# A fused attention and mixture-of-experts block: expert tiles ahead of the shared expert, with two tile tables

## The chip, the cores and the metric

The kernel runs on one core of a Trainium2 chip. The metric is the device time of one launch in microseconds, the median of the runs. Engines are named as in the profile: PE (matrix), ACT (scalar), DVE (vector), POOL (GpSimd), SP (the queue that issues plain DMAs).

## The reference

One transformer block over 16 sequences of 512 tokens with 128 channels, all in float32.

```python
x = x + linear_attention(layernorm(x))       # elu+1 features, causal, 128-token chunks; Wq Wk Wv Wo, biases
y = layernorm(x)                             # 8192 tokens
scores = softmax(y @ gate_w.T)               # 8 experts
idx = top_k(scores + gate_b, 2); w = scores[idx]
h = (y @ w1[e].T + b1[e]) * (y @ w3[e].T + b3[e])          # 128 -> 256, for each chosen expert e
a = swiglu(h)                                # even columns: gate, odd: linear, limit 7
routed = sum over the two e of w_e * (a @ w2[e].T + b2[e])
x = x + routed + shared_expert(y)            # the same block with weights of its own, for every token
```

## The kernel before

The work is cut into 16 batches (`NB`) of 512 tokens. Every engine has an instruction stream written out by hand, with semaphores between them, so order and waits are those of the code.

*Attention, loop over batches i.* PE projects batch i (`project`: k into bank 1, q into bank 2, v into bank 3), places batch i-3 in the experts' regions (`place`, small matmuls that count tokens, bank 7), multiplies the scores of batch i-1 with v (`numerator`, banks 4 and 5), turns the second norm of batch i-2 (`turn_yn`, bank 6), turns the first norm of batch i+1 (`turn_xn`, bank 6 too, so it waits until ACT has copied the turned second norm out: `ynT_ready`), then `scores(i)` and the gate's `logits(i-2)` (bank 7). DVE goes in the same rhythm: `route_choice(i-3)` (softmax, top 2, the row `chosen` that `place` waits for), `features(i)`, `route_place(i-3)` (each token's slot), `residual(i-1)`, norm statistics, `diagonal(i)`, `rsqrt`, `route_logits(i-2)`.

*Dispatch.* A token's normed row, its result's row number and its weight form a row of 130 numbers. POOL sends each batch's rows to the tensor `disp` with eight indirect DMAs (`send`), into the region of the chosen expert. When all 16 batches are placed, DVE's `table()` works out for each of 39 tiles (`NT`) of 512 rows which expert and which rows it has; SP writes padding behind each region (8 DMAs, each after loading its address from `tab_pad`) and loads tiles (`tokens_in`) and their expert's weights (`weights_in`).

*Expert stage, loop over 55 units.* The list `units` holds 7 shared batches (`LEAD`), 39 tiles, then 9 shared batches. For unit u PE does four `up` matmuls (banks 0 to 3), turns the next unit's tile in between (`turn_tile`), and `down(u-1)`. DVE does `gate(u)`, `take_rows(u-2)`, `linear(u)`, `activate(u)`. `take_rows` of a tile adds the bias and multiplies with the weights into one of three `o_sb` buffers, after the scatter three tiles earlier has landed; it raises `rows_done`. POOL scatters a tile's rows to the tensor `res` (`scatter`, four indirect DMAs per tile, row numbers read from the loaded tile). SP asks for the weights of tile j (four buffers) when `rows_done` shows tile j-4, and for the tokens of tile j (eight buffers) when tile j-8 is scattered.

*End.* When all scatters have landed, SP loads each batch's two result rows per token (`results_in`, four buffers in the arena of the attention stage). POOL adds batches 0 to 4 (`EARLY`), two adds each; DVE adds batches 5 to 15 (`add_choice`, two adds each) after its last `take_rows`; SP stores each batch.

Of the kernel before, what the change touches and what calls it, by code (L numbers as in the profile page):

```python
# [35 lines left out]
LEAD = 7  # L36

EARLY = 5


def block_kernel(nc, x_in, w_up, w_down, attn_w, cols, rows, gate_w, b2rows, out):
# [16 lines left out]
    res = nc.dram_tensor("res", [DUMP + (NR + NS) * TOK, D], F32, kind="Internal").ap()  # L58
    wpack = nc.dram_tensor("wpack", [P, NE, W_ALL], F32, kind="Internal").ap()
    res_b = res[0:DUMP].rearrange("(b c p k) d -> b p c k d", c=CH, p=P, k=TOP_K)  # L60


    units = ([("s", n) for n in range(LEAD)] + [("t", j) for j in range(NT)] + [("s", n) for n in range(LEAD, NB)])
    NU = len(units)

    with ExitStack() as ctx:
# [38 lines left out]
        back = [arena[:, 2 * i * TOK:2 * (i + 1) * TOK].rearrange("p (c k d) -> p c k d", k=TOP_K, d=D) for i in range(4)]  # L105
# [17 lines left out]
        region0 = sb("region0", [1, NG])  # L123
        count = sb("count", [1, NR])
# [21 lines left out]
        pad = xg_all  # L146
        xg = [xg_all[:, i] for i in range(8)]
        xT = [sb(f"xT{i}", [P, TOK]) for i in range(2)]
# [5 lines left out]
        o_sb = [sb(f"o_sb{i}", [P, CH, D]) for i in range(3)]  # L154
# [19 lines left out]
        tab_step, pad_tab, tile_tab, padded, spare_ids, spared, pad_zero, pad_ids = sem("tab_step"), sem("pad_tab"), sem("tile_tab"), sem("padded"), sem("spare_ids"), sem("spared"), sem("pad_zero"), sem("pad_ids")  # L174
# [6 lines left out]
        scattered = [sem(f"scattered{i}") for i in range(3)]  # L181
        back_in = [sem(f"back_in{i}") for i in range(4)]
# [6 lines left out]
        def tiles_before(u):  # L189

            return min(max(u - LEAD, 0), NT)

        def unit_of(j):
            return LEAD + j

        def unit_of_batch(n):
            return n if n < LEAD else n + NT

# [4 lines left out]
        def scattered_in(j):  # L203
            return 16 * CH * (j // 3 + 1)
# [8 lines left out]
        def _(sp):  # L213
# [23 lines left out]
            for n in range(NB):  # L237
                second_copy(n)
                if n == 3:
                    sp.wait_ge(spare_ids, 1)  # L240
                    sp.dma_start(disp[NR * REGION:].rearrange("(s p c) d -> p s c d", p=P, c=CH),
                                 pad[:, 0:NS]).then_inc(spared, 16)

            sp.wait_ge(pad_ids, 1)
            sp.wait_ge(pad_tab, 1)
            for e in range(NR):
                r = sp.value_load(tab_pad[0:1, e:e + 1], min_val=0, max_val=NR * REGION - TOK)
# [805 lines left out]
```

## Time and profile before

| | us |
|---|---|
| median of 3 runs (532.1 to 534.39) | 532.81 |
| profiled execution, its own time | 529.21 |
| its span in the trace | 527.5 |
| busy: PE / DVE / POOL / ACT | 454.0 / 410.2 / 303.9 / 272.3 |

The profiled execution is another launch than the three timed ones; 1.7 us of its time lie outside the span. Busy shares are means over stages with different limits: attention to about 200 us, the handover to 235, shared and expert units to 504, the end to 527.5.

### The profile page before, as it was taken

The page shows a single profiled execution, that of the slowest core. Times are in us where ns is not written, and L with a number is a line of the kernel's source. Part 1 is how long each engine was busy: PE and PEld are TensorE (multiplying, and loading weights), DVE is VectorE, ACT ScalarE, POOL GpSimd, SP SyncE. Part 2 cuts the span into 40 slices and gives each one's busy share as a digit, 9 for nine tenths or more (in the row PEclk, how much of TensorE's full clock was granted, in tenths as well). Part 3 has the DMA queues.
Part 4 walks back from the last instruction along what each step waited for, and adds up shares of the span by engine and source line. Part 5 has one row for each costly group of instructions (what it writes and reads, how often), then busy time and mean ns, then how long its engine had stood idle before and what let it go on. Part 6 is the DMA issues. An engine that isn't in the chain of part 4 may idle for free.

```text
span 527.5 us, 8037 instructions
## 1 busy us (share of the span) xinstructions
PE 454.0 (86%) x2178; PEld 291.3 (55%) x2178; DVE 410.2 (78%) x1331; ACT 272.3 (52%) x537; POOL 303.9 (58%) x333
## 2 busy tenths in 40 slices
PE   1799998999999897659999999999999999999910
PEld 1467776776777685335556555555555555545400
DVE  4356878888888774867779998987887879797975
ACT  3467777777777752513445555554545454433400
POOL 4000666666666767471027777777777777775600
PEclk9899999999999996979999999999999999999975
DMA  8950126222222222166115666655656565115969
GB/s 238 310 89 20 57 78 217 67 69 69 67 67 70 84 68 74 48 216 209 49 39 177 197 200 184 183 167 161 188 173 183 167 185 163 70 55 175 274 200 323
DMA packets 61630, 74.24 MB, mean 141 GB/s; under 512 B 8528, under 2 KB 43728, under 8 KB 61584
## 3 DMA queue, kind: packets, MB, share of 16 engines
q1 hardware_dynamic: 52496, 54.95, 36.3%
q0 software_dynamic: 9088, 18.76, 9.9%
q8 instruction: 18, 0.29, 0.2%
q14 instruction: 28, 0.23, 0.2%
HBM read 42.56 MB, written 30.42 MB: 138 GB/s over the span
## 4 chain that ended last, share of the span: by engine, by line
PE 45%; POOL 27%; issue 11%; DVE 10%; DMA 3%; ACT 3%; SPq 2%; DVEq 0%; ACTq 0%
POOL res L766 27%; PE bank L870 8%; PE bank L944 7%; PE bank L902 6%; PE bank L837 4%; PE bank L886 3%; PE bank L878 3%; PE bank L963 3%; PE bank L881 3%; PE bank L841 2%; PE bank L929 2%; PE bank L865 2%; ACT ynT L374 1%; DMA arena<-res 1%; DVE gate_act L617 1%
## 5 line engine op out<-in xcount | busy, mean ns | idle before, releaser
L766 POOL DMA_INDIRECT res<-o_sb,xg_all x156 | 156.8, 1005 | 80.5 <-issue 47.0
L760 POOL DMA_INDIRECT disp<-ynb,slot x128 | 124.4, 972 | 105.9 <-DVE slot L569 71.2
L944 PE MATMUL bank<-xT,wt 128*128 128x512 f32 x312 | 148.1, 598 | 6.7 <-DMA wt<-wpack 6.5
L944 PEld LDWEIGHTS bank<-xT,wt 128*128 128x128 f32 x312 | 53.2, 190 | 46.9 <-issue 35.4
L944 PE MATMUL bank<-ynT,shared_w 128*128 128x512 f32 x128 | 59.7, 605 | 0.9 <-DVE lin L626 0.9
L963 PEld LDWEIGHTS bank<-wt,act 128*128 128x128 f32 x312 | 41.0, 191 | 18.7 <-issue 17.4
L637 DVE SCALAR_TENSOR_TENSOR act<-lin,glu 128x512 f32<-128x512 f32 x55 | 41.0, 745 | 1.9
L648 DVE TENSOR_TENSOR o_sb<-bank,wt 128x512 f32<-128x512 f32 x39 | 26.8, 686 | 18.9 <-DMA res<-o_sb,xg_all 18.5
L963 PE MATMUL bank<-wt,act 128*128 128x128 f32 x312 | 41.1, 275 | 0.0
L404 ACT ACTIVATE glu<-gate_act 128x512 f32<-128x512 f32 x55 | 34.2, 622 | 10.3 <-DVE gate_act L620 10.3
L902 PE MATMUL bank<-arena 128*128 128x128 f32 (+2 forms) x224 | 38.8, 326 | 0.0
L944 PEld LDWEIGHTS bank<-ynT,shared_w 128*128 128x128 f32 x128 | 23.5, 197 | 23.5 <-issue 21.5
L398 ACT ACTIVATE xT<-bank 128x512 f32<-128x512 f32 x39 | 23.3, 597 | 20.8 <-PE bank L837 20.8
L870 PE MATMUL bank<-v,a_off 128*128 128x129 f32 x192 | 32.4, 293 | 0.0
L902 PEld LDWEIGHTS bank<-arena 128*128 128x128 f32 x224 | 29.8, 198 | 4.4 <-issue 0.3
L837 PEld LDWEIGHTS bank<-ident,xg_all 128*128 128x128 f32 x156 | 19.5, 141 | 20.6 <-issue 20.6
L390 ACT ACTIVATE h31g<-bank,wt 128x512 f32<-128x512 f32 x20 | 13.7, 687 | 31.8 <-PE bank L944 28.1
L390 ACT ACTIVATE h30g<-bank,wt 128x512 f32<-128x512 f32 x19 | 13.1, 688 | 31.4 <-PE bank L944 25.1
L651 DVE TENSOR_TENSOR o_sb<-o_sb,xg_all 128x512 f32<-128x512 f32 x39 | 27.0, 693 | 1.3
L620 DVE TENSOR_SCALAR gate_act<-gate_act 128x512 f32<-128x512 f32 x55 | 26.4, 481 | 1.9
L629 DVE TENSOR_SCALAR lin<-lin 128x512 f32<-128x512 f32 x55 | 26.4, 480 | 1.9
L870 PEld LDWEIGHTS bank<-v,a_off 128*128 128x128 f32 x192 | 26.5, 200 | 2.2 <-issue 0.2
(151 smaller groups left out, 833.4 us busy)
## 6 DMA issues: line engine op xcount, KB each, us to landing
wt<-wpack SPq DMA_DIRECT2D x39, 386.0 KB, 3.4
xg_all<-disp SPq DMA_DIRECT2D x39, 260.0 KB, 2.9
arena<-res SPq DMA_DIRECT2D x16, 512.0 KB, 5.9
acc<-in_x SPq DMA_DIRECT2D x16, 256.0 KB, 5.4
ynb<-ynb SPq DMA_DIRECT2D x16, 256.0 KB, 2.6
out<-acc SPq DMA_DIRECT2D x16, 256.0 KB, 5.8
res<-o_sb,xg_all POOLq DMA_INDIRECT x156
wpack<-in_w_up SPq DMA_DIRECT2D x1, 2304.0 KB, 13.1
```

Source lines behind the costliest of these rows:

```text
L390: act_e.activation(h3[u % 2][half][:], bank[2 * half][:], ACT.Identity, bias=bias_of(u, 2 * half)).then_inc(h3_copied, 1)
L404: act_e.activation(glu[u % 2][:], gate_act[u % 2][:], ACT.Gelu_apprx_sigmoid).then_inc(glu_ready, 1)
L637: dve.scalar_tensor_tensor(act[r][:], lin[r][:], 1.0, glu[r][:], ALU.add, ALU.mult).then_inc(act_ready, 1)
L648: dve.tensor_tensor(o_sb[i % 3][:], got, wt[i % 4][:, W_B2:W_BIAS].unsqueeze(1).to_broadcast([P, CH, D]), ALU.add).then_inc(biased, 1)
L651: dve.tensor_tensor(o_sb[i % 3][:], o_sb[i % 3][:], xg[i % 8][:, :, D + 1:].to_broadcast([P, CH, D]), ALU.mult).then_inc(rows_done, 1)
L760: pool.indirect_dma_start(out=disp, out_offset=bass.IndirectOffsetOnAxis(ap=slot[:, n, k, c:c + 1], axis=0), in_=ynb[b][:, k, c], in_offse ...
L766: pool.indirect_dma_start(out=res, out_offset=bass.IndirectOffsetOnAxis(ap=xg[j % 8][:, c, D:D + 1].bitcast(U32), axis=0), in_=o_sb[j % 3] ...
L837: i = pe.transpose(dst[:, c * P:(c + 1) * P], src(c), ident[:])
L870: i = pe.matmul(dst, w, v1[n % 2][:, s], start=False, stop=(c % 2 == 1 and s == c))
L902: return pe.matmul(dst, kf[:, s * P:(s + 1) * P], qf[:, t * P:(t + width) * P], start=True, stop=True)
L944: pe.matmul(bank[k][:], w[:, k * P:(k + 1) * P], x, start=True, stop=True).then_inc(up_mm, 1)
L963: m = pe.matmul(bank[4 + r][:, c * D:(c + 1) * D], act[r][:, c * P:(c + 1) * P], w[:, W_DOWN:W_DOWN + D], start=(kind == "t"), stop=(kind ...
```

## The change

- The list of units is now 39 tiles, then all 16 shared batches.
- There are two tables. `table(0)` runs in the attention loop, after batch 11 is placed, and gives 12 tiles (`FULL`) that are certainly full by then; `table(1)` runs after batch 15 and gives the other 27. The first tiles are loaded when batches 9 to 11 are sent. Padding is kept in the new tensor `pad` and copied from there, after the weights of tiles 4 and 5 are asked for.
- The second norm is turned in bank 3 (that of v) for batches 0 to 13, so `turn_xn` no longer waits for its copy; `turn_yn(n)` waits for v of batch n+2 instead. Early tiles are turned in bank 6 alone.
- After the last scores, the routing of batches 14 and 15 is put ahead of other work, and tiles 0 and 1 stand where shared units 0 and 1 stood.
- `o_sb` has nine buffers (`NO`). `take_rows` copies a tile's row numbers to `ids_of`, from which the scatter reads; SP asks for tokens when `rows_done` shows tile j-8.
- POOL adds nine batches (`EARLY`), DVE seven; results have eight buffers (four more in the space of the tiles).

```diff
-LEAD = 7
-EARLY = 5
+HELD = 4
+FULL = 12
+ONE_BANK = 8
+EARLY = 9
+NO = 9
...
-    units = ([("s", n) for n in range(LEAD)] + [("t", j) for j in range(NT)] + [("s", n) for n in range(LEAD, NB)])
+    units = [("t", j) for j in range(NT)] + [("s", n) for n in range(NB)]
...
+        def xT_bank(j):
+            return bank[6 if j < ONE_BANK else 6 + j % 2]
+        def yn_bank(n):
+            return bank[3 if n < NB - 2 else 6]
...
             def tokens_in(j):
                 if j >= 8:
-                    sp.wait_ge(scattered[(j - 8) % 3], scattered_in(j - 8))
+                    sp.wait_ge(rows_done, unit_of(j - 8) + 1)
...
             sp.wait_ge(w_packed, 64)
             sp.wait_ge(tile_tab, 1)
-            for j in range(4):
+            weights_in(0)
+            for n in range(NB - HELD - 3, NB - HELD):
+                sp.wait_ge(sent[n % 3], sent_in(n))
+            sp.wait_ge(pad_kept, 16)
+            for j in range(3):
+                tokens_in(j)
+                weights_in(j + 1)
+            for j in range(3, 8):
+                tokens_in(j)
+            second_copy(NB - 2)
+            second_copy(NB - 1)
+            for j in range(4, 6):
                 weights_in(j)
+            sp.wait_ge(pad_tab, 1)
+            for e in range(NR):
+                r = sp.value_load(tab_pad[0:1, e:e + 1], min_val=0, max_val=NR * REGION - TOK)
+                sp.dma_start(disp[bass.ds(r, TOK)], pad[e * TOK:(e + 1) * TOK]).then_inc(padded, 16)
+            for j in range(6, 8):
+                weights_in(j)
+            for j in range(8, FULL):
+                tokens_in(j)
+                weights_in(j)
+            sp.wait_ge(tile_tab, 2)
...
-            def table():
-                filled = base[NB % 2][0:1, :]
+            def table(part):
+                filled = base[(NB - HELD * (1 - part)) % 2][0:1, :]
...
-                    if i >= 3:
-                        dve.wait_ge(scattered[i % 3], scattered_in(i - 3))
+                    if i >= NO:
+                        dve.wait_ge(scattered[i % NO], scattered_in(i - NO))
+                    dve.tensor_copy(ids_of[:, i % 16], xg[i % 8][:, :, D].bitcast(U32))
...
                 if i >= 2:
                     route_logits(i - 2)
+                if i == NB - HELD + 2:
+                    table(0)
...
             def turn_xn(n):
                 pe.wait_ge(xn_ready, n + 1)
-                if n >= 3:
-                    pe.wait_ge(ynT_ready, n - 2)
...
             def turn_yn(n):
                 pe.wait_ge(yn_ready, n + 1)
-                pe.wait_ge(xnT_ready, min(n + 3, NB))
+                if n < NB - 2:
+                    pe.wait_ge(v_ready, n + 3)
...
```

What stands where, in three places. PE, from the second norm of batch 14 (`ynb2`) on, before: rows of the last numerator, the first two shared units (`ynT,shared_w`) and the routing matmuls (`gate_sb`, `chosen`) between them.

```order
L837 MATMUL bank6<-ident,ynb2 128x128 x4
...
L870 MATMUL bank5<-v1_1,a_diag 128x129
L944 MATMUL bank0<-ynT,shared_w 128x512
L944 MATMUL bank1<-ynT,shared_w 128x512
L929 MATMUL bank7<-gate_sb,ynT 128x8 x4
L944 MATMUL bank2<-ynT,shared_w 128x512
L944 MATMUL bank3<-ynT,shared_w 128x512
L944 MATMUL bank0<-ynT,shared_w 128x512
L895 MATMUL bank7<-chosen,before_bf 128x40
...
L963 MATMUL bank4<-shared_w,act0 128x128 x4
```

The same place now; `xg_all` is a loaded tile, `xT0,wt0` its turned rows and its weights.

```order
L897 MATMUL bank6<-ident,ynb2 128x128 x4
...
L993 MATMUL bank7<-gate_sb,ynT 128x8 x4
...
L928 MATMUL bank5<-v1_1,a_diag 128x129
L897 MATMUL bank6<-ident,xg_all 128x128 x4
L1008 MATMUL bank0<-xT0,wt0 128x512
L1008 MATMUL bank1<-xT0,wt0 128x512
L954 MATMUL bank7<-chosen,before_bf 128x40
...
L1008 MATMUL bank2<-xT0,wt0 128x512
L1008 MATMUL bank3<-xT0,wt0 128x512
L897 MATMUL bank6<-ident,ynb0 128x128 x4
L993 MATMUL bank7<-gate_sb,ynT 128x8 x4
```

The logits of batch 14 moved in front of the second half of the numerator, the placing of batch 14 in front of the third `up`, and the turning of a tile stands ahead of each unit. DVE at the end of the routing, before: the table ends just ahead of `activate(0)` (`act0`).

```order
L601 TENSOR_REDUCE tile_row<-reached_step 1x39
L603 SCALAR_TENSOR_TENSOR tab_row<-tile_no,tile_row 1x39
L637 SCALAR_TENSOR_TENSOR act0<-lin0,glu0 128x512
L626 SCALAR_TENSOR_TENSOR lin1<-bank3,col,h31l 128x512
L629 TENSOR_SCALAR lin1<-lin1 128x512
L637 SCALAR_TENSOR_TENSOR act1<-lin1,glu1 128x512
L617 SCALAR_TENSOR_TENSOR gate_act0<-bank1,col,h30g 128x512
```

Now `act0` stands ahead of the last placing and of the second table (27 columns), which is followed by `linear(1)`, `activate(1)` and `gate(2)`.

```order
L692 SCALAR_TENSOR_TENSOR act0<-lin0,glu0 128x512
L672 SCALAR_TENSOR_TENSOR gate_act1<-bank1,wt1,h31g 128x512
...
L605 TENSOR_REDUCE slot<-r_sel 128x8
...
L649 SCALAR_TENSOR_TENSOR tab_row<-tile_no,tile_row 1x27
L681 SCALAR_TENSOR_TENSOR lin1<-bank3,wt1,h31l 128x512
L684 TENSOR_SCALAR lin1<-lin1 128x512
L692 SCALAR_TENSOR_TENSOR act1<-lin1,glu1 128x512
L672 SCALAR_TENSOR_TENSOR gate_act0<-bank1,wt2,h30g 128x512
```

PE's first `down` thus no longer has the table ahead of it. SP's queue around the padding, before: padding (`tab_pad`, `disp`), then weights.

```order
L247 TENSOR_LOAD tab_pad
...
L248 DMA disp<-xg_all 128x520
L253 TENSOR_LOAD tab_e
...
L254 DMA wt0<-wpack 128x772
```

Now the weights of tiles 4 and 5 (`wt0`, `wt1` for the second time) stand ahead of the eight paddings, those of tiles 6 and 7 (`wt2`, `wt3`) behind them.

```order
L271 DMA wt0<-wpack 128x772
...
L271 DMA wt1<-wpack 128x772
L297 TENSOR_LOAD tab_pad
...
L298 DMA disp<-pad 16x4160
...
L270 TENSOR_LOAD tab_e
...
L271 DMA wt2<-wpack 128x772
```

The padding moved from a place ahead of all weights to one between the sixth and the seventh tile's.

## Rows read from the trace of the kernel before

**Rows 1.** The page: span.

```profile
span 527.5 us, 8037 instructions
```

**Rows 2.** Busy time by stage: stretch, us, then each engine, clock, DMA.

```profile
260.60:345.00 84.40, 84.40 (x356) 49.56 (x355) 74.29 (x120) 44.15 (x71) 54.98 (x55) 1.00 0.52 157
345.00:452.60 107.60, 100.94 (x407) 58.12 (x406) 89.25 (x146) 51.17 (x81) 82.59 (x83) 1.00 0.59 172
```

**Rows 3.** Waits, whole run: total us, times, longest.

```profile
DVE o_sb L648 <- DMA res<-o_sb,xg_all: 18.5, 18, 2.7
...
PE bank L837 <- ACT ynT L374: 10.1, 13, 0.8
...
DVE r_max L518 <- PE bank L929: 5.1, 14, 0.7
```

**Rows 4.** Timeline of one attention iteration: start, us, instruction, [idle before].

```profile
141.83 0.19 DVE L518 TENSOR_REDUCE r_max<-bank 128x4 f32<-128x32 f32 x1 [0.31 <-PE bank L929]
...
144.78 0.18 DVE L548 TENSOR_TENSOR chosen<-onehot 128x32 bf16<-128x32 bf16 x1
...
146.63 0.59 ACT L351 ACTIVATE v<-bank 128x512 f32<-128x512 f32 x1
...
149.84 0.63 PE L837 MATMUL bank<-ident,arena 128*128 128x128 f32 x4 [0.78 <-ACT ynT L374]
```

**Rows 5.** Timeline of the handover.

```profile
225.17 0.17 DVE L578 CAST tab_pad<-base 1x8 int32<-1x8 f32 x1
...
229.20 0.19 DVE L603 SCALAR_TENSOR_TENSOR tab_row<-tile_no,tile_row 1x39 int32<-1x39 f32 x1
...
230.13 0.76 PE L841 MATMUL bank<-bias_hl,pair 33*128 33x512 f32 x1 [5.70 <-DVE act L637]
...
235.54 0.75 DVE L617 SCALAR_TENSOR_TENSOR gate_act<-bank,col,h30g 128x512 f32<-128x512 f32 x1 [3.70 <-ACT h30g L390]
```

**Rows 6.** Busy time and granted clock in two stretches of the handover.

```profile
198.00:210.00 12.00, 8.07 (x36) 6.57 (x36) 4.97 (x35) 3.40 (x10) 9.33 (x11) 0.58 0.23 73
...
227.00:235.50 8.50, 5.37 (x14) 3.40 (x15) 4.63 (x12) 0.68 (x1) 6.39 (x7) 0.60 0.72 265
```

**Rows 7.** Gates of tiles on DVE: two neighbours; then odd tiles, first and last.

```profile
289.80 0.75 DVE L617 SCALAR_TENSOR_TENSOR gate_act<-bank,wt,h31g 128x512 f32<-128x512 f32 x1 [0.38 <-PE bank L944]
...
294.57 0.75 DVE L617 SCALAR_TENSOR_TENSOR gate_act<-bank,wt,h30g 128x512 f32<-128x512 f32 x1 [0.36 <-PE bank L944]
...
L617 DVE SCALAR_TENSOR_TENSOR gate_act<-bank,wt,h31g x20: 737/750/752, 260.6 to 452.6; 128x512 f32<-128x512 f32 x20
```

**Rows 8.** POOL: the last send; all scatters (ns min/median/max, first and last start).

```profile
239.33 0.97 POOL L760 DMA_INDIRECT disp<-ynb,slot  x1 [0.30 <-issue]
...
L766 POOL DMA_INDIRECT res<-o_sb,xg_all x156: 963/967/1488, 273.6 to 476.6; - x156
```

**Rows 9.** SP's queue: eight paddings; landing of line L254, the weights.

```profile
226.42 9.00 SPq L248 DMA_DIRECT2D disp<-xg_all  x8
...
DMA to landing us min/median/max: 3.1/3.4/4.8
```

**Rows 10.** Timeline of the end: gates of shared units, adds on POOL and DVE.

```profile
477.41 0.75 DVE L617 SCALAR_TENSOR_TENSOR gate_act<-bank,col,h30g 128x512 f32<-128x512 f32 x1 [1.28 <-PE bank L944]
...
482.36 0.75 DVE L617 SCALAR_TENSOR_TENSOR gate_act<-bank,col,h31g 128x512 f32<-128x512 f32 x1 [1.28 <-PE bank L944]
...
487.02 1.33 POOL L777 TENSOR_TENSOR acc<-acc,arena 128x512 f32<-128x512 f32 x1
...
494.54 0.74 DVE L617 SCALAR_TENSOR_TENSOR gate_act<-bank,col,h31g 128x512 f32<-128x512 f32 x1
...
498.39 0.75 DVE L617 SCALAR_TENSOR_TENSOR gate_act<-bank,col,h30g 128x512 f32<-128x512 f32 x1
...
504.33 5.40 DVE L660 TENSOR_TENSOR acc<-acc,arena 128x512 f32<-128x512 f32 x8
...
523.31 1.42 DVE L660 TENSOR_TENSOR acc<-acc,arena 128x512 f32<-128x512 f32 x2 [0.69 <-DMA arena<-res]
```

More of the change, by code:

```diff
@@ L145, in block_kernel @@
         xg_all = sb("xg_all", [P, 8, CH, ROW])
-        pad = xg_all
         xg = [xg_all[:, i] for i in range(8)]
+        xg_flat = xg_all[:].rearrange("p j c d -> p (j c d)")
+        back = back_low + [xg_flat[:, 2 * i * TOK:2 * (i + 1) * TOK].rearrange("p (c k d) -> p c k d", k=TOP_K, d=D) for i in range(4)]
+        ids_of = sb("ids_of", [P, 16, CH], U32)
         xT = [sb(f"xT{i}", [P, TOK]) for i in range(2)]
@@ L153, in block_kernel @@
         act = [sb(f"act{i}", [P, TOK]) for i in range(2)]
-        o_sb = [sb(f"o_sb{i}", [P, CH, D]) for i in range(3)]
+        o_sb = [sb(f"o_sb{i}", [P, CH, D]) for i in range(NO)]
         bank = [ctx.enter_context(nc.psum_tensor(f"bank{k}", [P, TOK], F32)) for k in range(8)]
@@ L235, in second_copy @@
                 sp.dma_start(ynb[b][:, 1, :, 0:D], ynb[b][:, 0, :, 0:D]).then_inc(copied[b], 16)
-            for n in range(NB):
+            for n in range(NB - 2):
                 second_copy(n)
@@ L432, in _ @@
             to_ynT(NB - 1)
-            copy_h3(1, 0)
             route_exp(NB - 1)
             gelu(0)
-            copy_h3(1, 1)
-            gelu(1)
-            for u in range(2, NU):
+            to_xT(1)
+            for u in range(1, NU):
                 copy_h3(u, 0)
-                if u + 1 < NU and units[u + 1][0] == "t":
+                if u + 1 < NT:
                     to_xT(u + 1)
@@ L581, in table @@
+                dve.scalar_tensor_tensor(count[:], filled, 0.0 if part else -float(TOK - 1), region0[:, 0:NR], ALU.add,
+                                         ALU.subtract).then_inc(tab_step, 1)
+                dve.wait_ge(tab_step, done + 1)
                 dve.tensor_tensor(full[:], across(count[:], [1, NR, NB]), fills[:], ALU.is_gt).then_inc(tab_step, 1)
-                dve.wait_ge(tab_step, 2)
+                dve.wait_ge(tab_step, done + 2)
                 dve.reduce_sum(tiles[:], full[:], AX_X).then_inc(tab_step, 1)
-                dve.wait_ge(tab_step, 3)
+                dve.wait_ge(tab_step, done + 3)
@@ L590, in table @@
-                dve.scalar_tensor_tensor(start[:], first[:], -float(TOK), region0[:], ALU.mult, ALU.add)
-                dve.tensor_tensor(reached[:], across(tile_no[:], [1, NT, NG]), first[:].unsqueeze(1).to_broadcast([1, NT, NG]),
-                                  ALU.is_ge).then_inc(tab_step, 1)
-                dve.wait_ge(tab_step, 6)
+                dve.wait_ge(tab_step, done + 5)
+                dve.scalar_tensor_tensor(start[:], first[:], -float(TOK), regions[:], ALU.mult, ALU.add)
@@ new lines, in table @@
+                if part == 0:
+                    dve.tensor_tensor(upto[:], first[:, 0:NR], tiles[:], ALU.add)
+                    dve.tensor_scalar(below[:], first[:, 0:NR], float(FULL), None, ALU.min).then_inc(tab_step, 1)
+                    dve.wait_ge(tab_step, 10)
+                    dve.scalar_tensor_tensor(taken[:], upto[:], float(FULL), below[:], ALU.min, ALU.subtract).then_inc(tab_step, 1)
+                    dve.wait_ge(tab_step, 11)
+                    dve.scalar_tensor_tensor(region1[:, 0:NR], taken[:], float(TOK), region0[:, 0:NR], ALU.mult, ALU.add)
@@ L708, in _ @@
             rsqrt(NB + 2)
[L709 removed]
+            route_place(NB - 2)
             gate(0)
[L711 removed]
             linear(0)
[L713 removed]
             route_logits(NB - 1)
+            route_choice(NB - 1)
+            activate(0)
             gate(1)
[L716 removed]
             route_place(NB - 1)
[L718 to L719 removed]
+            table(1)
             linear(1)
```

201 lines of the change are left out of this document (111 added, 90 removed).

## Prediction

> **What bounds the kernel now.** I read the busy time by stage first, then the waits of the whole run, then the timeline at each seam. The span of 527.5 us [rows 1] is a chain of four parts, each with another limit.
>
> *Attention* goes at some 11.5 us per batch. PE is nearly dense; its one wait per iteration is 0.78 us for ACT's copy of the turned second norm, before the first norm is turned into the same bank [rows 4], 10.1 us in 13 waits [rows 3]. DVE is close behind: in an iteration it waits 0.31 us for PE's logits at `r_max` [rows 4], 5.1 us in 14 waits [rows 3].
>
> *Handover.* After the last scores everything hangs on DVE's small routing operations and the table. The table runs from 225.17 to 229.39 [rows 5]. PE's first `down` waits 5.70 us for `activate(0)` behind it; only then come the `up` matmuls of unit 2, whose gate starts at 235.54 [rows 5]. PE's granted clock is 0.58 and 0.60 of full in two stretches here [rows 6]: the lower level, 1.2 GHz, for most of each.
>
> *Units.* Up to 345 PE is busy 84.40 of 84.40 us; from 345 to 452.6 it lacks 6.7 us [rows 2]. The tile pitch is 4.77 us where PE bounds it (294.57 less 289.80 [rows 7]). Over all 39 tiles it is 192.0/38 = 5.05 (260.6 to 452.6, 20 odd gates standing for 39 [rows 7]). The difference is the scatter: 156 starts in 203.0 us, 1.31 each [rows 8], 5.24 per tile. DVE waits 18.5 us in 18 tiles for one of the three `o_sb` [rows 3].
>
> *End.* The last gate starts at 498.39, the adds on DVE at 504.33, the last ends at 524.73 [rows 10], and 2.8 us later the span is over [rows 1]: 29.1 us from the last gate.
>
> **The change, part by part.**
>
> *Turning in the bank of v.* It takes away PE's 0.78 us in 13 iterations, at most 10.1 us. I don't take it all: behind it stands DVE, where `residual` to `route_choice` leads to `chosen`, which PE's `place` needs. The only slack that this loop shows is the 0.31 us at `r_max`. So about 0.3 per iteration: -4 us; bounds 0 and -10.1. The added wait (v of batch n+2 copied, before `turn_yn(n)`) costs nothing as long as ACT is on time. The copy ends at 147.22; the turn of the first norm starts at 149.84, and with its 0.78 of wait and 0.6 for four equal matmuls of the second norm ahead of it, the turn in question starts at 148.4 [rows 4], 1.2 us after the copy. `turn_xn`, the scores and the logits stand behind it on PE.
>
> *table(0)* stands on DVE ahead of batch 12's choice, which PE's `place(12)` waits for, so it is on the path. The table took 4.2 us [rows 5]. With 12 columns in place of 39 I take off about 1.2 and add 0.6 for four more 8-wide operations (0.17 for such a one [rows 5]): 3.6, less 0.2 of slack: +3.4. Bounds: 2 and 4.8.
>
> *Handover, from place(13) to gate(2).* The same chain of small operations remains. Turning tile 0, its copy and two `up` matmuls now stand ahead of `place(14)`, two gates and a `linear` ahead of the last choice: I go along DVE's order operation by operation, and the last table ends 1.2 us later against its start of the chain. But what follows is shorter: PE has done `up(2,0)` and `up(2,1)` while the table ran, so gate(2) follows `linear(1)` and `activate(1)` directly, 1.9 us after the table instead of 6.1 (235.54 less 229.39 [rows 5]): -4.2. So gate(2) starts at 235.54 - 4 + 3.4 + 1.2 - 4.2 = 231.9. Bounds: 230 if PE stays at 2.4 GHz, 236 if it is at 1.2 GHz in two more places.
>
> *Early loads.* Tile 0 is wanted at about 211. Batch 11's sends end four batches before the last (240.3 [rows 8]); at eight sends of 0.97 and 0.30 [rows 8], 10.2 us per batch, that is 199. Its tokens have 12 us; hidden. `second_copy(14)` now stands behind eight loads on SP, and POOL's third group of batch 14 behind it; by the same count that group goes out at 225 (240.3 less 12 sends), over 15 us after the loads. Nothing is charged.
>
> *Padding ahead of weights 6 and 7.* Here a wait is added. SP asks for weights 5 when tile 1 is done (gate(2) + 7.1, by DVE's order from gate(2) at 4.5 us per unit), then issues eight paddings at 1.12 us each (9.00/8 [rows 9]), and only then asks for weights 6: issued at about +18.3, landed 3.4 us later [rows 9], +21.7. PE wants them at about +16.8. So PE stands 4.9 us; behind SP's padding wait the weights 7 and tokens 8, which are not late. Bounds: 3 (paddings issued in 0.9 us each) and 8 (landing at the longest, 4.8 [rows 9], and behind the paddings in the rings). After such an idle time PE runs at 1.2 GHz for a while, as after 227 [rows 6]: +2, bounds 0 and 4.
>
> *Units.* Nine `o_sb` end the wait for scatters. The sends end about 236, the scatters then take 39 x 5.24 = 204 us, to 441; PE's rows are ready in time for each, and at the last tile PE is some four tiles ahead, less than nine. So PE bounds all tiles: 4.77 us. The copy to `ids_of` costs DVE 0.17 us (a small cast [rows 5]) out of 0.36 to 0.38 idle [rows 7]: hidden; at 0.5 it would be +5 us in all. Shared units go at 4.95 (482.36 less 477.41 [rows 10]).
>
> *Adds on POOL.* 18 adds at 1.33 [rows 10], some 24 us, beside the shared units, from about 446. They slow DVE: from 482.36 to 494.54 two units took 12.2 us, the next 3.85 [rows 10]; from 477.41 to 498.39 four units took 21.0 instead of 19.8, so 14 us of POOL adds cost 1.2. For 24 us: +2.5, bounds 1 and 5. In exchange DVE's tail has 14 adds instead of 22, and all their data landed: 14 x 0.675 (5.40/8 [rows 10]) = 9.5 us instead of 20.4.
>
> POOL's add takes 1.33 us against 0.675 on DVE [rows 10]. The Trainium skill (GPSIMD Engine Reference, "8. Key points") says that elementwise work is about twice as fast on VectorE, and that the two share their SBUF interfaces, so it speaks for leaving these adds on DVE. By that rule the eight adds would stay in the tail, 5.4 us, and save the 1.3 us more of contention; by the rows POOL's time there is idle time, and the move is worth 4 us. I go by the rows.
>
> *Sum.* gate(2) at 231.9. Then 36 tile pitches of 4.77 (171.7), 16 shared of 4.95 (79.2), 4.9 + 2 for the weights, 2.5 of contention: the last gate at 492.2, against 498.39. From there 6.0 to the adds as before, 9.5, and 2.8: 510.5. Against 527.5 that is -17.0: -3.6 to gate(2), -2.6 in the units, -10.8 in the end. With the 1.7 us outside the span the profiled execution would take 512.2 instead of 529.21; the runs' median stands 3.6 above that one before, so I put the median at 516.
>
> **The rivals.** A difference under 0.5% (2.7 us) can't be told from none.
> - *Attention gains all of PE's wait* (10.1 instead of 4): 510. For it: PE is the engine that waits on the chain. Against it: DVE's 0.31 is all the slack that it shows. Chance 0.12.
> - *The paddings don't hold the weights* (issued faster, or tile 2 done later than I think): 509. For it: the new copies have 16 long rows instead of 128 short ones. Against it: the address load before each is the same. Chance 0.13.
> - *Weights pace the tile stage; slower than before.* Weights of tile j are asked for when tile j-4 is done, about 5.2 us before PE wants them; issue 1.1 and landing 3.4 leave 0.7, and the copy to `ids_of` takes 0.17 of it. From a landing of 3.9 on, each 0.1 us costs 36 x 0.1 = 3.6 us; at 4.4 all the gain of 17 is gone, and at 4.8, the longest seen [rows 9], it is 548. Against it: with the same weights, tokens and scatters in flight up to 345 PE had no idle time [rows 2]. Chance 0.06.
> - *The early tiles don't come early.* If tile 0's rows land only when the second table's would, PE starts tiles when it now starts unit 2, and the 3.6 us to gate(2) turn into a loss of some 8: 528, no change. For it: SP must wait for sends of batch 11, whose POOL queue also holds for the spare rows in iteration 5. Against it: the 12 us of slack above. Chance 0.05.
>
> **How the numbers follow.** Forecast 0.64, with its own range 509 to 523 (handover, stall and contention at their bounds, half of them together). The two better cases have 0.25; both together give 503. The two worse ones have 0.11. The range 503 to 527 leaves out most of the slower rival and the extremes of handover and clock, under 0.2. Faster by over 0.5% (below 530.1): all but the slower rival and half of the late-tile one, with a little for what I don't see: 0.87; within 0.5%: 0.07; slower: 0.06.
>
> **What would show it.** In the changed trace: attention's pitch 11.2 to 11.3 with no wait of PE on ACT's copy at `turn_xn`; a PE wait of about 3.3 us at `place(12)`; gate(2) near 232; one PE wait of 4 to 6 us for weights at the first matmul of tile 6; tile gates 4.77 apart from there on and no DVE wait for `o_sb`; scatters over by about 441; POOL adds from about 446 to 470 with DVE units of 5.7 to 6 us beside them; 14 DVE adds without waits at the end, some 18 us from the last gate to the end of the span. Wrong it would be if tile gates stand wider apart than 4.9, if the clock stays at 1.2 GHz in more than two stretches of the handover, or if attention's pitch comes down to 10.8.

## The result, and the profile after

The changed kernel takes 515.47 us (median of 4 runs, 514.62 to 515.75) against 533.6 us before (4 runs, 532.1 to 537.08; the 532.81 stated ahead is the median of three of them): a ratio of 0.967, 95% interval 0.9629 to 0.971. The profiled execution took 515.41 us. The whole fell about as predicted, but the parts have other shares in it.

The page (span, and the granted clock of PE in 40 slices of 12.8 us, in tenths):

```profile
span 513.7 us, 8094 instructions
PEclk9999999999999997779979999999999999999995
```

The span is 13.8 us below that of [rows 1]; 17.0 were predicted. Slices 16 to 18 and 21 (193 to 231 and 257 to 270) are not at full clock.

Attention: a turn and two projections of PE, 22.43 us for two iterations, and, over the whole run, PE's waits for `chosen` and for weights (us, times, longest):

```profile
146.22 0.60 PE L897 MATMUL bank<-ident,ynb 128*128 128x128 f32 x4
146.66 0.60 PE L897 MATMUL bank<-ident,arena 128*128 128x128 f32 x4
150.29 1.10 PE L935 MATMUL bank<-arena,attn_sb 128*128 128x512 f32 x2
...
172.72 1.10 PE L935 MATMUL bank<-arena,attn_sb 128*128 128x512 f32 x2
```

```profile
PE bank L954 <- DVE chosen L584: 10.6, 14, 3.9
PE bank L1008 <- DMA wt<-wpack: 8.6, 2, 7.8
```

The pitch is 11.21 us. PE's 0.78 us between the two turns [rows 4] is gone; in its place PE waits some 0.3 us in every iteration at `place`. What paces attention now is a ring through both engines. Rows of one round:

```profile
146.42 0.17 DVE L543 RECIPROCAL rden<-bank 128x2 f32<-128x2 f32 x1 [0.75 <-PE bank L928]
150.82 0.17 DVE L522 SCALAR_TENSOR_TENSOR shift<-mv,rstd 128x8 f32<-128x8 f32 x1
150.90 0.18 DVE L554 TENSOR_REDUCE r_max<-bank 128x4 f32<-128x32 f32 x1
153.84 0.17 DVE L584 TENSOR_TENSOR chosen<-onehot 128x32 bf16<-128x32 bf16 x1
154.07 0.19 PE L954 MATMUL bank<-chosen,before_bf 128*128 128x40 bf16 x1 [0.31 <-DVE chosen L584]
```

From the residual (`rden`) to `chosen` DVE works for 7.6 us, in which it waits 0.29 us for ACT; PE then does `place` and the numerator, 3.6 us, for which the next residual waits (it stands at 157.65). DVE's wait for the logits at `r_max` [rows 4] is gone: DVE has the longer part of the ring, and the rest of PE's work has the 0.3 us as slack.

Handover: timeline of DVE and PE (start, us, instruction, idle before).

```profile
187.34 0.16 DVE L649 SCALAR_TENSOR_TENSOR tab_row<-tile_no,tile_row 1x12 int32<-1x12 f32 x1
190.42 0.19 PE L954 MATMUL bank<-chosen,before_bf 128*128 128x40 bf16 x1 [3.17 <-DVE chosen L584]
202.85 0.21 PE L954 MATMUL bank<-chosen,before_bf 128*128 128x40 bf16 x1 [3.93 <-DVE chosen L584]
205.99 1.72 PE L993 MATMUL bank<-gate_sb,ynT 128*128 128x8 f32 x8
223.17 3.75 PE L1008 MATMUL bank<-xT,wt 128*128 128x512 f32 x4 [2.75 <-issue]
232.65 0.17 DVE L649 SCALAR_TENSOR_TENSOR tab_row<-tile_no,tile_row 1x27 int32<-1x27 f32 x1
234.59 0.74 DVE L672 SCALAR_TENSOR_TENSOR gate_act<-bank,wt,h30g 128x512 f32<-128x512 f32 x1
235.72 0.16 DVE L703 COPY ids_of<-xg_all 128x4 uint32<-128x4 uint32 x1
```

Gate(2) stands at 234.59, 1.8 us behind the end of the table (1.9 predicted), yet only 0.95 us earlier than before [rows 5]; 231.9 was predicted. The granted clock in three stretches points to the cause, which e7 tests: behind each long wait PE runs at the lower level, 1.2 GHz, for most of what follows; before the change there were two such stretches [rows 6] (columns: stretch, us, busy time of PE, PEld, DVE, ACT, POOL, clock, DMA).

```profile
190.00:196.00 6.00, 5.58 (x34) 4.99 (x35) 2.90 (x13) 0.03 (x1) 2.73 (x3) 0.72 0.73 212
203.00:211.00 8.00, 8.00 (x38) 7.19 (x37) 3.37 (x26) 0.83 (x2) 5.23 (x6) 0.50 0.64 212
220.00:228.00 8.00, 5.25 (x18) 2.80 (x17) 4.06 (x23) 3.50 (x6) 5.55 (x6) 0.62 0.18 58
```

Weights and tiles: SP's queue at the paddings, PE at tile 6, a window of the tile stage, all scatters.

```profile
238.03 4.71 SPq L271 DMA_DIRECT2D wt<-wpack  x2
243.51 9.70 SPq L298 DMA_DIRECT2D disp<-pad  x8
253.98 1.46 SPq L271 DMA_DIRECT2D wt<-wpack  x2
...
259.05 3.78 PE L1008 MATMUL bank<-xT,wt 128*128 128x512 f32 x4 [7.77 <-DMA wt<-wpack]
```

```profile
262.00:415.80 153.80, 153.80 (x642) 90.29 (x642) 141.99 (x257) 79.66 (x128) 115.54 (x114) 1.00 0.61 181
```

```profile
L825 POOL DMA_INDIRECT res<-o_sb,ids_of x156: 963/967/1488, 239.6 to 448.5; - x156
```

One stall of 7.77 us for weights (PE's other wait for weights, 0.83 us at tile 4, stands ahead of the paddings), then 1.9 us more for four `up` matmuls at the lower clock (3.78 where the same four took 1.88 at tile 5), and from 262 on PE never stops until the last tile: the 18.5 us of DVE waits for `o_sb` [rows 3] are gone. The last scatter starts at 448.5, 33 us behind the last tile's gate (415.8), and only the loads of the results wait for it. They are later than predicted: scatters over by 441 and POOL's adds from 446 to 470 were forecast; the scatters start 1.35 us apart instead of 1.31 and from 239.6 instead of 236, and the adds run from 455.0 to 481.2.

End: two DVE units, one beside POOL's adds and one behind them, and the tail.

```profile
480.04 1.47 DVE L684 TENSOR_SCALAR lin<-lin 128x512 f32<-128x512 f32 x1
484.65 0.43 DVE L684 TENSOR_SCALAR lin<-lin 128x512 f32<-128x512 f32 x1
495.63 0.75 DVE L672 SCALAR_TENSOR_TENSOR gate_act<-bank,col,h30g 128x512 f32<-128x512 f32 x1 [1.15 <-PE bank L1008]
501.58 4.06 DVE L716 TENSOR_TENSOR acc<-acc,arena 128x512 f32<-128x512 f32 x6
505.56 5.39 DVE L716 TENSOR_TENSOR acc<-acc,xg_all 128x512 f32<-128x512 f32 x8
```

From the last gate to the end it is 18.1 us (29.1 before [rows 1, 10]; 18.3 predicted).

### The profile page after: what moved, and what is told of

Its sections match the earlier page's. It is cut to its first block, busy times and chain, and to the rows that moved or that the text cites. A ratio compares the mean times of both kernels' runs of the same rounds, so it can differ in the third digit from the quotient of the medians.

```text
span 513.7 us, 8094 instructions
## 1 busy us (share of the span) xinstructions
PE 458.0 (89%) x2178; PEld 295.6 (58%) x2178; DVE 414.3 (81%) x1382; ACT 267.7 (52%) x537; POOL 319.8 (62%) x341
## 4 chain that ended last, share of the span: by engine, by line
PE 59%; DVE 29%; issue 6%; SPq 2%; ACT 2%; DMA 2%; DVEq 0%; ACTq 0%
PE bank L1008 31%; PE bank L928 9%; PE bank L1031 8%; PE bank L897 4%; DVE acc L547 4%; DVE stats L498 3%; PE bank L923 2%; DVE a_diag L536 2%; DVE mv L503 2%; DVE r_idx L574 2%; DVE lin L684 1%; PE bank L901 1%; DVE gate_act L672 1%; DVE acc L716 1%; DVE r_top L570 1%
## 5 line engine op out<-in xcount | busy, mean ns | idle before, releaser
L825 POOL DMA_INDIRECT res<-o_sb,ids_of x156 | 156.8, 1005 | 53.3 <-issue 47.2
L819 POOL DMA_INDIRECT disp<-ynb,slot x128 | 128.5, 1004 | 97.1 <-DVE slot L605 61.8
L1008 PE MATMUL bank<-xT,wt 128*128 128x512 f32 x312 | 151.4, 609 | 12.1 <-DMA wt<-wpack 8.6
L1008 PEld LDWEIGHTS bank<-xT,wt 128*128 128x128 f32 x312 | 54.5, 195 | 52.2 <-issue 42.1
L1008 PE MATMUL bank<-ynT,shared_w 128*128 128x512 f32 x128 | 57.6, 592 | 0.0
L692 DVE SCALAR_TENSOR_TENSOR act<-lin,glu 128x512 f32<-128x512 f32 x55 | 43.0, 781 | 1.9
L684 DVE TENSOR_SCALAR lin<-lin 128x512 f32<-128x512 f32 x55 | 29.1, 529 | 1.9
L675 DVE TENSOR_SCALAR gate_act<-gate_act 128x512 f32<-128x512 f32 x55 | 27.8, 505 | 1.9
L928 PE MATMUL bank<-v,a_diag 128*128 128x129 f32 x128 | 28.0, 302 | 0.0
```

The source lines that it names most:

```text
L675: dve.tensor_scalar(gate_act[r][:], gate_act[r][:], LIMIT, None, ALU.min).then_inc(ga_ready, 1)
L684: dve.tensor_scalar(lin[r][:], lin[r][:], LIMIT, -LIMIT, ALU.min, ALU.max).then_inc(lin_ready, 1)
L692: dve.scalar_tensor_tensor(act[r][:], lin[r][:], 1.0, glu[r][:], ALU.add, ALU.mult).then_inc(act_ready, 1)
L819: pool.indirect_dma_start(out=disp, out_offset=bass.IndirectOffsetOnAxis(ap=slot[:, n, k, c:c + 1], axis=0), in_=ynb[b][:, k, c], in_offse ...
L825: pool.indirect_dma_start(out=res, out_offset=bass.IndirectOffsetOnAxis(ap=ids_of[:, j % 16, c:c + 1], axis=0), in_=o_sb[j % NO][:, c], in ...
L928: i = pe.matmul(dst, w, v1[n % 2][:, s], start=False, stop=(c % 2 == 1 and s == c))
```

## The experiments

All are edits of the changed kernel; each ratio is to the kernel before, run beside the edit. Its median was 532.3 to 534.7 us in the four groups of runs, so medians of different groups can differ by some 2 us from that alone. The profiled executions differ by up to 2.1 us in their first 30 us, where the code is all but the same (last section), so the table counts from one row, the q projection of batch 1 (27.84 before, 29.14 after; e10's expectation counts from the row ahead of it, the k projection at 28.28, the third in all, which gives its 485.4). Differences of rows in us: to the last q projection (attention), from there to gate(2) (handover), between gates of units, from the last gate to the end of the span, and the sum.

```
                     median  ratio, 95% interval      attn.  handov. 2-6    6-12   12-38   38-54  tail   sum
before               (533.6) 1                        161.15 46.55   gates 2 to 54: 262.85        29.11  499.66
after                515.47  0.967  .9629 to .971     155.58 49.87   28.34  28.70  124.15  79.85  18.07  484.56
e1_pads_spread       509.83  0.9568 .9519 to .9617    155.43 49.89   19.39  32.02  125.59  80.61  18.08  481.01
e2_pads_later        517.71  0.9722 .9674 to .977     155.56 49.89   19.41  40.66  123.91  80.37  18.08  487.88
e3_old_turn          524.18  0.9845 .9796 to .9894    161.17 50.58   28.10  29.13  126.86  80.44  18.10  494.38
e4_three_osb         522.26  0.9805 .9757 to .9854    155.37 49.96   28.25  29.45  130.00  80.79  18.02  491.84
e5_early5            516.81  0.9697 .9665 to .973     155.46 49.87   27.82  28.93  125.25  78.32  23.37  489.02
e6_table_late        512.69  0.9614 .9579 to .965     155.42 48.61   27.56  29.69  124.17  79.96  18.04  483.45
e7_filler            510.98  0.9603 .957 to .9636     155.42 45.92   27.55  29.26  123.92  79.34  18.05  479.46
e8_early13           511.95  0.9607 .957 to .9643     155.54 49.88   27.74  28.96  123.91  82.29  13.46  481.78
e9_pads_two          507.28  0.9488 .9435 to .9542    155.44 49.87   19.51  30.15  124.32  80.12  18.01  477.42
e10_all              498.26  0.9311 .9253 to .9369    155.44 43.81   19.16  30.28  125.27  83.10  12.68  469.74
e11_all_table_early  498.06  0.9333 .9275 to .9391    155.52 43.84   18.74  30.72  123.92  81.81  13.55  468.10
```

**The paddings.** e1: one after each load of weights (shortened; `pad_out(e)` issues one padding).

```diff
-            for j in range(4, 6): weights_in(j)
-            sp.wait_ge(pad_tab, 1)
-            for e in range(NR): ...          # eight paddings
-            for j in range(6, 8): weights_in(j)
-            for j in range(8, FULL): tokens_in(j); weights_in(j)
+            for j in range(4, FULL):
+                if j >= 8: tokens_in(j)
+                weights_in(j)
+                if j == 4: sp.wait_ge(pad_tab, 1)
+                pad_out(j - 4)               # one padding
```

> One padding is issued after each of the weights of tiles 4 to 11, in place of eight in a row ahead of the weights of tile 6. Theory (the block of paddings on SP's queue, 9.7 us, is what keeps weights 6 back): PE's wait of 7.8 us at the first up of tile 6 and the 1.9 us at the lower clock behind it go; a single padding of 1.2 us keeps each weights load back by little, so at most 1 us of waits is left in all. Span 504 to 506, time about 506, ratio to the kernel before 0.949. Rival A: weights 6 come late for another reason (tile 2 done too late, or landing slowed by other transfers), then the wait stays and the time stays at 515. Rival B: the padding rows now land so late that tokens 12 wait for them, then a wait of some us at the turning of tile 12 appears and the gain is less than half.

The stall at tile 6 is gone: gates 2 to 6 take 19.39 us, 8.95 less. But the sum falls by 3.6 only (the median by 5.6): the last padding is now issued at 271.27, and PE waits at tile 12.

```profile
271.27 0.52 SPq L294 DMA_DIRECT2D disp<-pad  x1
276.12 0.34 SPq L277 DMA_DIRECT2D xg_all<-disp  x1
...
279.04 0.66 PE L896 MATMUL bank<-ident,xg_all 128*128 128x128 f32 x4 [2.55 <-DMA xg_all<-disp]
```

Theory right, and rival B too: 3.3 us come back between gates 6 and 12. Another 1.4 are lost between gates 12 and 38, in four tiles that take 0.1 to 0.9 us longer than 4.77; of that one wait of PE for weights, 0.59 us, is on record, and the rest is not explained.

e2: the block of eight behind the weights of tiles 6 and 7.

```diff
-            for j in range(4, 6):
+            for j in range(4, 8):
                 weights_in(j)
             ...                              # eight paddings
-            for j in range(6, 8):
-                weights_in(j)
```

> The block of eight paddings is moved behind the weights of tiles 6 and 7. Theory (the block on the queue holds whatever weights stand behind it): no wait at tile 6; SP now reaches the paddings when tile 3 is done, the weights of tile 8 are asked for some 9.7 us later and PE waits 7 to 8 us at the first up of tile 8, then runs at the lower clock for a few us. Time as after, 514 to 517. Rival: the wait at tile 6 belongs to the second table or to the first loads in the stage, then moving the block leaves it at tile 6, or it vanishes and the time falls to about 506.

The stall moves to tile 8 and is longer (517.7 us, 0.7 above what was expected), since tile 8's tokens stand behind the block ahead of its weights:

```profile
253.87 9.58 SPq L298 DMA_DIRECT2D disp<-pad  x8
264.37 0.35 SPq L277 DMA_DIRECT2D xg_all<-disp  x1
...
268.01 1.12 PE L895 MATMUL bank<-ident,xg_all 128*128 128x128 f32 x4 [9.16 <-DMA xg_all<-disp]
```

So it is the block on SP's queue: whatever stands behind it waits.

e9: two paddings after each of the weights of tiles 4 to 7 (`if j < 8:` two calls of `pad_out` in e1's loop).

> Two paddings are issued after each of the weights of tiles 4 to 7, so that the last is out some 15 us earlier than with one after each of eight. Theory (the spread paddings took the stall at tile 6 away, 9.0 us from gate(2) to gate(6), and the late ninth to twelfth paddings' places gave 3.3 us back as a wait for the tokens of tile 12): gate(2) to gate(6) again about 19.4 us, gate(6) to gate(12) 28.6 to 29 us and not 32.0, the time 505 to 507.5. Rival A (two paddings after one load are already enough to hold the weights that follow): waits for weights of 1 to 2 us at tiles 5 to 8, time 508 to 511. Rival B (once the stall is gone the weights' own loop of load and use, with little slack, takes most of it back over the 30 tiles after): gate(12) to gate(38) some 2 us or more above 124.2, time 508 or more.

The time is as the theory had it: 7.1 us less in the sum, 8.2 in the median. Gates 2 to 6 stay at 19.5, but gates 6 to 12 take 30.15 and not 28.6 to 29: PE waits 1.34 us for the tokens of tile 8, which stand behind two paddings. Of rival A's waits for weights 0.52 us (tile 4) and 0.86 (tile 5) are there. Gates 12 to 38 take 124.3, so rival B falls.

**The turning.** e3: the second norm turned in bank 6 for all batches.

```diff
             def yn_bank(n):
-                return bank[3 if n < NB - 2 else 6]
+                return bank[6]
...
             def turn_xn(n):
                 pe.wait_ge(xn_ready, n + 1)
+                if n >= 3:
+                    pe.wait_ge(ynT_ready, n - 2)
...
-                if n > 2:
-                    pe.wait_ge(ynT_ready, n - 2)
...
-                if n < NB - 2:
-                    pe.wait_ge(v_ready, n + 3)
-                else:
-                    pe.wait_ge(xnT_ready, NB)
+                pe.wait_ge(xnT_ready, min(n + 3, NB))
```

The last two places, in `project` and `turn_yn`, put the waits that go with the bank back too.

> The second norm is turned in bank 6 again for every batch, and the first norm's turn waits for ACT's copy of it. Theory (DVE stands close behind PE in attention, so PE's wait of 0.78 us per iteration was worth only the 0.3 us of slack): attention's pitch goes from 11.21 back to about 11.55, the last project starts 4 us later, time +4, about 519.5, ratio 0.974. Rival A (PE alone bounds attention): +10, 525. Rival B (the bank had nothing to do with it, the 4 us came from the tables or the order of code): within 1 us of after.

```profile
150.24 0.63 PE L897 MATMUL bank<-ident,arena 128*128 128x128 f32 x4 [0.78 <-ACT ynT L411]
```

The wait is back, and attention takes 161.17 us, as before the change (161.15): the edit is worth 5.6 us, more than the theory's 4 and half of rival A's 10, though the time, 524.2, lies next to rival A's 525. The sum is 9.8 us up, because 0.7 more is lost in the handover and 3.5 behind gate(2), 2.7 of it between gates 12 and 38, though the stall at tile 6 is as long: PE waits for weights seven times (9.7 us in all; in after twice, 8.6). Four of these waits, 1.9 us, lie between gates 12 and 38. Why the weights come later there was not settled; e1, e5 and e10 also show 125.3 to 125.6 in that stage, where the others but e4 have 123.9 to 124.3 for the same code. In e5 no wait stands beside it, so a lack of slack in the weights there is likely and not shown. Differences of some 1.5 us between gates 12 and 38 thus need not be an effect of the edit.

**The nine buffers.** e4: `NO = 3`.

> Three buffers for a tile's rows in place of nine. Theory (POOL's scatters go at 1.34 us each, 5.36 per tile, and PE's tiles at 4.77; with nine buffers PE is allowed to run ahead): DVE waits for o_sb again in most tiles, the tile pitch over the stage goes from 4.77 to some 5.1 to 5.3, and PE loses 10 to 16 us between the first tiles and the last; the wait for weights at tile 6 takes up to 5 us of it back, since the scatters catch up meanwhile. Time 523 to 529, ratio about 0.985. Rival (the units of before were slow for other reasons, such as bandwidth or the weights): no more than 3 us above after, with few waits for o_sb.

```profile
DVE ids_of L703 <- DMA res<-o_sb,ids_of: 11.0, 10, 1.5
```

The waits for scatters are back (they stand at the copy, the first instruction of `take_rows`), and gates 12 to 38 take 130.00 us: 7.3 us more in the sum, 6.8 in the median. That is just under the range of the theory: the stall at tile 6 had let the scatters catch up, as it said.

**The adds.** e5: `EARLY = 5`; e8: `EARLY = 13`.

> POOL adds five batches instead of nine (10 adds instead of 18), DVE adds eleven (22 instead of 14). Theory by rows (POOL's time beside the shared units is idle time and its adds cost DVE little): the last gate comes 0.8 to 1 us earlier, since 8 adds of 1.3 us less stand beside DVE, the tail from the last gate to the end grows by 8 x 0.67 = 5.4 us, time +4 to +4.6, about 519.8. Rival, by the rule that elementwise work is about twice as fast on VectorE and the two engines share their way to SBUF: the eight adds on DVE cost no more than they saved, time 514 to 516.

> POOL adds thirteen batches (26 adds), DVE three (6 adds). Theory (a DVE add costs 0.67 us at the end, one on POOL about 0.12 us of DVE's time beside it, as long as POOL is done in time): the tail from the last gate falls from 18.1 to about 13, the last gate comes 1 us later, time -4, 511.5. POOL's adds at 2.9 us per batch end at about 493, before the last gate. Rival (results of batches 9 to 12 land later, or POOL becomes the last to finish): time 515 or above, and the chain of work that ends last runs over POOL.

Per four batches moved from DVE to POOL the tail falls by 5.3 us (5 to 9) and 4.6 (9 to 13), and gates 38 to 54 take 1.5 and 2.4 us more. From 5 to 9 that is 3.8 us won, from 9 to 13 2.2: the theory of e8 had put the price beside the units at 1. The medians agree for e8, 3.5 us below after. For e5 they don't decide: its median is only 1.3 us above after, next to the rival's 514 to 516, and the intervals of the two ratios overlap. In its profiled execution, which starts 1.7 us earlier, the sum is 4.5 above, 3.8 of it in the two stages that the edit touches. The rows thus speak for the theory, by one execution of each. What POOL takes from DVE is seen best in e8, in one unit beside the adds (the first three rows) and one behind them:

```profile
482.46 0.73 DVE L681 SCALAR_TENSOR_TENSOR lin<-bank,col,h31l 128x512 f32<-128x512 f32 x1
483.23 1.35 DVE L684 TENSOR_SCALAR lin<-lin 128x512 f32<-128x512 f32 x1
484.61 1.64 DVE L692 SCALAR_TENSOR_TENSOR act<-lin,glu 128x512 f32<-128x512 f32 x1
...
498.07 0.74 DVE L681 SCALAR_TENSOR_TENSOR lin<-bank,col,h30l 128x512 f32<-128x512 f32 x1
498.84 0.43 DVE L684 TENSOR_SCALAR lin<-lin 128x512 f32<-128x512 f32 x1
499.30 0.69 DVE L692 SCALAR_TENSOR_TENSOR act<-lin,glu 128x512 f32<-128x512 f32 x1
```

The operation that reads a bank keeps its time; those that read SBUF alone take two to three times as long.

**The handover.** e6: the first table one iteration later, ahead of `residual(14)`.

```diff
                 if i >= 3:
                     route_place(i - 3)
+                if i == NB - HELD + 3:
+                    table(0)
                 if i >= 1:
                     residual(i - 1)
...
-                if i == NB - HELD + 2:
-                    table(0)
```

> The first table stands on DVE one iteration of the attention loop later, where DVE waits for PE (3.8 us at the logits of batch 14), ahead of the residual of batch 14, not ahead of the choice of batch 12. Theory (the table's 3.46 us are on the path where they stand now and can be hidden): PE's wait of 3.17 us at place(12) goes, gate(0) 1 to 3 us earlier, time 512.5 to 514.5. Rival A (the handover's chain takes it all): gate(2) where it is, time 515. Rival B (tokens 0 come late, since the table then ends some 10 us later): PE waits for tile 0's tokens and the time goes to 518 or more.

```profile
185.87 0.19 PE L954 MATMUL bank<-chosen,before_bf 128*128 128x40 bf16 x1 [0.17 <-DVE chosen L584]
198.70 0.21 PE L954 MATMUL bank<-chosen,before_bf 128*128 128x40 bf16 x1 [5.87 <-DVE chosen L584]
```

The handover falls by 1.3 us (the median by 2.8): PE's 3.17 us at batch 12 are gone, but its wait at batch 13 grows from 3.93 to 5.87. More than the 1.3 of the median's 2.8 can't be put down to the edit; the profiled execution starts 1.4 us earlier than after's.

e7: matmuls that nobody reads, ahead of PE's waits.

```diff
+            def fill(dst, k):
+                for _ in range(k):
+                    pe.matmul(dst[:], ident[:], attn_sb[:].rearrange("p a f -> p (a f)"), start=True, stop=True)
...
+                if i == NB - 1:
+                    fill(bank[6], 3)
                 if i >= 3:
                     place(i - 3)
...
+            fill(bank[6], 4)
             place(NB - 3)
...
+            pe.wait_ge(y_ready, NB)
+            fill(bank[4], 2)
             up(1, 0)
```

> Nine matmuls of 512 columns, whose result nobody reads, are put on PE ahead of its waits at the places of batches 12 and 13 and ahead of the up matmuls of tile 1, so that PE is busy where it waited. They leave nothing of the computation out. Theory (the granted clock falls to the lower level after PE's waits, and the numerator, the logits and the up matmuls that then take twice as long are on the path to gate(2)): granted clock at or near 1.00 over 190 to 230, gate(2) 3 to 5 us earlier, time 510.5 to 512.5. Rival A (DVE's chain of small operations covers PE's slow stretches): clock up, gate(2) within 1 us, time 515. Rival B (the matmuls stand in the way when the awaited row is there): 1 to 2 us slower.

```profile
186.00:203.00 17.00, 16.03 (x97) 11.30 (x96) 11.98 (x76) 5.75 (x16) 10.62 (x13) 1.00 0.78 250
203.00:212.00 9.00, 6.13 (x32) 3.33 (x30) 7.54 (x46) 3.80 (x9) 7.00 (x9) 1.00 0.43 136
212.00:220.00 8.00, 7.33 (x19) 4.39 (x20) 4.20 (x23) 3.22 (x5) 6.17 (x7) 0.57 0.26 83
220.00:228.00 8.00, 7.65 (x35) 4.24 (x34) 6.44 (x26) 4.40 (x7) 4.77 (x6) 1.00 0.14 46
```

One stretch at the lower clock is there in place of three, 212 to 220 (0.57), behind a wait that had no filler (2.07 us for ACT at the turn of batch 15). The handover takes 45.92 us, 4.0 less. The clock's fall was on the path.

**Together.** e10 has e9's paddings, e6's table, thirteen batches on POOL, and `fill` with six ahead of `place(13)`, two ahead of `turn_yn(15)`, two ahead of `up(1, 0)`. e11 is the same, with the table where the change has it and three and four fillers ahead of `place(12)` and `place(13)`.

> All that helped, together: two paddings after each of the weights of tiles 4 to 7, the first table hidden in DVE's wait, PE kept busy through its waits of the handover (six idle-time matmuls ahead of the place of batch 13, two ahead of the turn of batch 15, two ahead of the up matmuls of tile 1), thirteen batches added by POOL. Theory (each stands in another stage, so they add up: 8.5 in the tile stage, 4 to 5 in the handover, 2.8 in the end): span from the third projection 469 to 471 against 485.4, time 498 to 501. Rival (the stages are coupled by the weights' loop and by POOL's scatters, which begin no earlier than gate(2) and take 5.36 us per tile: with PE faster, POOL's adds begin later against the last gate and the tail grows): time 503 to 506.

> As the one with all, but the first table stands where the change put it, and the idle-time matmuls stand ahead of the places of batches 12 (three) and 13 (four). Theory (the table's place is worth 1.3 us by itself, and with PE's clock held up there is more slack on DVE's side of the handover, not less, so its 3.4 us stay on the path): 1 to 3 us above the one with all. Rival (the late table only moves PE's wait from batch 12 to batch 13): the same time within 1 us.

The page of e11:

```profile
span 495.8 us, 8138 instructions
PEclk9999999999999999999999999999999999999996
```

The parts add up: e9, e7 and e8 alone give 7.1, 5.1 and 2.8 us of the sum, 15.0; e11 gives 16.5, with two more matmuls, ahead of `turn_yn(15)`, which e7 lacks; its handover is 2.1 us shorter than that of e7. From its third projection (27.56) e10 takes 471.0 us to the end of its span, at the edge of the theory's 469 to 471, and its time is within 498 to 501. Medians of 498.3 and 498.1 beat both kernels. With PE kept busy the place of the table makes no difference any more (43.81 and 43.84): e11's theory of 1 to 3 us is wrong and its rival right; in e10 the clock still fell once (0.82 from 203 to 211, 1.00 in e11), so what the late table would be worth at full clock stays open.

## Why the prediction was right, and which terms were off

The direction, the stall and the median (516.0 against 515.47) held; four terms were mis-sized (turning, handover, stall, and what the median stands above the profiled execution), and they partly cancel: that the median came out within 0.6 us of the forecast is in part luck. One of the prediction's own signs of being wrong did occur, the lower clock in more than two stretches of the handover. Counted from batch 1, the change took 15.1 us: 5.6 in attention, minus 3.3 in the handover, 1.8 from gate(2) to the last, 11.0 in the end. A start 1.3 us later in the profiled execution makes it 13.8 of span.

- *Turning*: predicted -4, measured -5.6 (e3). The mechanism was right: the chain through DVE to `chosen` took over, and PE kept 0.3 us of wait. The step "about 0.3 per iteration" took DVE's wait for PE as the whole slack; but without that wait `r_max` also overlaps the end of `shift` by 0.09 us (150.90 against 150.82 and 0.17), and the pitch fell by 0.37, from 11.58 to 11.21. The first of these iterations fell by 0.76, nearly all of PE's wait: `place`, where DVE holds PE now, begins one iteration later.
- *table(0)*: 3.17 us of wait at `place(12)`, 3.4 predicted. But moving the table off that place (e6) brought gate(2) only 1.3 forward; what it costs in its new place was not measured.
- *Handover*: predicted +0.4 from the last projection to gate(2), measured +3.3. The step that failed in size is the +1.2 for the chain, which went along DVE's operations and left PE's matmuls at the lower clock to the bound "236 if it is at 1.2 GHz in two more places". That bound is near what happened, with three stretches at the lower level. e7 gives back 4.0, more than the 2.9 that the forecast lacked; two such stretches had been there before.
- *Early loads*: hidden, as predicted; PE waits for no token of tiles 0 to 3.
- *Padding ahead of weights 6 and 7*: predicted 4.9 + 2, measured 7.77 + 1.9; without the block gates 2 to 6 take 8.95 us less (e1). SP asked for weights 6 at 253.98, 19.4 us after gate(2) where +18.3 was predicted: the eight paddings took 9.70 and not 9.0; the landing took 5.0 and not 3.4. The stall is still within the bounds of 3 and 8.
- *Nine buffers*: as predicted, no wait, and the copy to `ids_of` takes 0.16 us in DVE's idle time; 7.3 us by e4. The change from before is smaller (1.8 us from gate(2) to the last), because the stall and POOL's adds took most of what the buffers gained.
- *POOL's adds*: predicted +2.5 beside them. The eight units from gate 46 to 54 took 41.51, 1.9 more than 8 times 4.95; e5 and e8 price four batches at 1.5 and 2.4. Four units beside the adds took 5.6 to 5.9 us each (5.7 to 6 predicted). The Trainium skill (GPSIMD Engine Reference, "8. Key points"), weighed ahead of the run, spoke for leaving these adds on DVE. Its factor of two holds here, 1.46 us for an add on POOL (18 from 455.0 to 481.2) against 0.67 on DVE, and the part on the shared interfaces shows, as told under the adds. But e5 leaves them on DVE and is 3.8 us longer by its rows in the stages it touches (1.3 in the median), so by the rows the choice was right.
- *End*: 18.1 against 18.3.
- *The median*: it was put 3.6 us above the profiled execution, because it stood so before; after, the two are equal. That term was wrong by 3.6 and made good for the 3.2 us by which the span came out longer than forecast.

## What to carry to other kernels

A block of transfers on a queue costs its issue time to whatever stands behind it: put each piece behind a load that has slack, and early enough that the last piece is no new gate. Where PE waits for a chain of small operations, price what follows the wait at the lower clock (3.78 us for four `up` matmuls that take 1.88), or keep PE busy through it: here nine spare matmuls were worth 4 us of the handover. A stage freed of one wait can run into the next (in e1, the tokens of tile 12), so measure each edit alone and by stage.

## What had not been expected of the hardware

*The start.* The same first instructions take a different time in different executions: the q projection of batch 1 stood between 27.34 and 29.46 in the thirteen profiles. PE's eight matmuls of the first `v` took 2.08 us in after and 1.16 in e1:

```profile
19.64 2.08 PE L945 MATMUL bank<-wov,arena 128*128 128x128 f32 x8
```

```profile
19.16 1.16 PE L944 MATMUL bank<-wov,arena 128*128 128x128 f32 x8
```

The granted clock on record from 19 to 23 is 1.00 in after and 0.86 in e1, so it doesn't explain the difference. An edit of 2 us or less has to be judged from a row behind that point.

*DVE beside POOL.* With POOL's adds running, DVE's `lin` (SBUF in and out) takes 1.35 us in place of 0.43 and `act` (two SBUF inputs) 1.64 in place of 0.69, while operations that read a bank stay at 0.73. The Trainium skill (SBUF — State Buffer, "Who interferes with whom") says that a DVE operation with two SBUF inputs contends with a GpSimd one that reads SBUF, that one in a two-port mode, which `tensor_scalar` can enter, contends too, and that one with at most one SBUF input outside these modes does not. The trace agrees for `act` and for the operations that read a bank; `lin` slows as the second kind would, but no row here shows its mode. It costs little here only while DVE has idle time: after, DVE waits 1.15 to 1.28 us for PE at a gate without POOL's adds, and none beside them.
